# A Mamba-and-FFN layer: h split in its own layout and turned by DMA transposes instead of on TensorE

### Which function is being tuned?

```python
def _L0_ffn_ref(x, w_gate_up, w_proj):              # f
    wq_gu = ternary_quant(w_gate_up)                # [2048, 256]
    gu = jnp.einsum('bsd,hd->bsh', x, wq_gu)
    gate, up = jnp.split(gu, 2, axis=-1)
    h = jax.nn.silu(gate) * up                      # 1024 hidden features
    hn = rms_norm(h)
    wq_p = ternary_quant(w_proj)                    # [256, 1024]
    return jnp.einsum('bsh,dh->bsd', hn, wq_p)

def _L0_attn_ref(...):                              # s
    proj = hidden_states @ in_proj_w.T              # gate 512, xBC 768, dt 64
    ...
    xBC = jax.nn.silu(conv)                         # 4 taps along the sequence
    ...
    dt = jax.nn.softplus(dt + dt_bias)
    y = _ssd(x * dt[..., None], dt * A, Bm, Cm)     # 64 heads of 8, state 128
    y = y + D[None, None, :, None] * x
    hg = y * jax.nn.silu(gate)
    y = hg * jax.lax.rsqrt(mean(hg * hg) + EPS) * norm_w
    return y @ out_proj_w.T
```

### What does the change do?

The normalized h is no longer formed in fp32. ScalarE writes h * rstd straight as the fp16 high half (hhi) in h's own layout, tokens on the partitions, and VectorE forms h * rstd - hhi as the low half (hlo) in one instruction at the end of the tile, before the decays of the next tile (pre). SyncE then turns each half with one DMA transpose, [128 x 1024] fp16, into hhiT and hloT; the issue stands behind the row transfers of the next tile in its queue. TensorE's turn_h, ScalarE's casts and VectorE's two subtractions from PSUM are gone, and the down projection waits for both transposes (hT_in). TensorE does carry ahead of prepare, VectorE the first scaling ahead of the first half of h. The waits that guarded TB ahead of turn_h stand ahead of turn_y now. For the front work that the first batch does for the second one, a table of its own (FIRST, FIRST_DT) gives other places to the first three convolutions and the dt steps.

```diff
@@ -89,10 +89,20 @@
 DT_AT = {(1, 0): range(0, 2), (1, 1): range(2, 5), (1, 2): range(5, 9), (1, 3): range(9, 12)}
 
 
+FIRST = {(0, 1): [("conv", 0)], (1, 0): [("conv", 1)], (1, 2): [("conv", 2)]}
+FIRST.update({at: parts for at, parts in FRONT.items() if at[0] >= 2})
+FIRST_DT = {(0, 0): range(0, 2), (0, 3): range(2, 5), (1, 1): range(5, 7), (1, 3): range(7, 9), (2, 0): range(9, 12)}
+
+
+def places(b):
+
+    return FRONT if b > 0 else FIRST
+
+
 def parts_of(b, i, j):
 
     if b + 1 < BATCH:
-        yield from ((b + 1, part, k) for part, k in FRONT.get((i, j), []) if b > 0 or part not in EARLY)
+        yield from ((b + 1, part, k) for part, k in places(b).get((i, j), []))
     if b + 2 < BATCH:
         yield from ((b + 2, part, k) for part, k in FRONT.get((i - TPB, j), []))
 
@@ -103,9 +113,9 @@
     return [sum(p == kind for p, _ in USES[:max(n, 0)]) for kind in ("conv", "gate")]
 
 
-def before(kind, i):
-
-    return sum(part == kind for (tile, _), parts in FRONT.items() if 0 <= tile < i for part, _ in parts)
+def before(b, kind, i):
+
+    return sum(part == kind for (tile, _), parts in places(b).items() if 0 <= tile < i for part, _ in parts)
 
 
 START = [("turn_x", 0), ("dt", 0), ("gate", 0), ("gate", 1), ("weights", 0), ("gate", 2), ("gate", 3),
@@ -114,7 +124,6 @@
...
-EARLY = "turn_x", "dt", "gate"
@@ -239,7 +248,9 @@
         tf = sb("tf", [P, 2, 512])
         gjunk = sb("gjunk", [P, P])
         hh = sb("hh", [P, 2, HID])
-        h, hn = hh[:, 0, :], hh[:, 1, :]
+        h = hh[:, 0, :]
+        hsplit = hh[:, 1, :].bitcast(F16)
+        hhi, hlo = hsplit[:, 0:HID], hsplit[:, HID:2 * HID]
         hss = sb("hss", [P, 1])
         hv = sb("hv", [P, 1])
         hr = sb("hr", [P, 1])
@@ -266,8 +277,8 @@
             seg_ps seg_exp g_ps bnat_ps bnat_sb g_diag coef_sb y_init
             home_x home_g scr_in v0_in v1_in v2_in v3_in v4_in v_mask pre_v pre_p pre_s
             item_ps scaled y_sum state_decay state_new
-            gu_ps ffn_silu ffn_h h_sumsq h_var h_rstd h_norm
-            hT_ps hhi_sb hlo_sb ffn_ps ffn_out
+            gu_ps ffn_silu ffn_h h_sumsq h_var h_rstd
+            hhi_sb hlo_sb hT_in ffn_ps ffn_out
             hg_sb hg_sumsq hg_var hg_rstd hgT_ps hgT_sb mamba_ps mamba_out
             out_ready out_stored""".split()
         s = {n: sem(n) for n in names}
@@ -351,6 +362,14 @@
                             .then_inc(s[f"v{k}_in"], 16)
                         r += n
 
+            def turn_h(t):
+                sp.wait_ge(s["hlo_sb"], t + 1)
+                if t > 0:
+                    sp.wait_ge(s["ffn_ps"], t)
+                for half, turned in ((hhi, hhiT), (hlo, hloT)):
+                    sp.dma_start_transpose(turned[:].rearrange("p (c t) -> p c t", t=P), half)\
+                        .then_inc(s["hT_in"], 16)
+
             def store(t):
                 sp.wait_ge(s["out_ready"], t + 1)
                 sp.dma_start(out[bass.ds(t * P, P), :], at_tile(xall, t)).then_inc(s["out_stored"], 16)
@@ -359,6 +378,7 @@
             for t in range(TILES):
                 if t < TILES - 1:
                     spread_rows(t + 1, (t + 1) % TPB)
+                turn_h(t)
                 if t > 0:
                     store(t - 1)
             store(TILES - 1)
@@ -476,24 +496,13 @@
                 mm(SCAN[(i + 1) % 2][:], bnat[:, i, :], sst[:], start=True, stop=True).then_inc(s["item_ps"], 1)
 
 
-            def turn_h(t):
-                pe.wait_ge(s["h_norm"], t + 1)
-                for g in range(2):
-                    for j in range(4):
-                        c = 4 * g + j
-                        last = nc.tensor.transpose(TB[g][:, P * j:P * (j + 1)], hn[:, P * c:P * (c + 1)], ident)
-                    last.then_inc(s["hT_ps"], 1)
-
             def ffn_down(t):
-                n = 0
-                for g in range(2):
-                    pe.wait_ge(s["hlo_sb"], 2 * t + g + 1)
-                    for c in range(4 * g, 4 * g + 4):
-                        for half in (hhiT, hloT):
-                            last = mm(OB[:, 0:DM], half[:, P * c:P * (c + 1)],
-                                      wq[:, KT * 2 * HALVES + c // 2, DM * (c % 2):DM * (c % 2 + 1)],
-                                      start=n == 0, stop=n == 2 * HT - 1)
-                            n += 1
+                pe.wait_ge(s["hT_in"], 32 * t + 32)
+                for n in range(2 * HT):
+                    c = n // 2
+                    last = mm(OB[:, 0:DM], (hhiT, hloT)[n % 2][:, P * c:P * (c + 1)],
+                              wq[:, KT * 2 * HALVES + c // 2, DM * (c % 2):DM * (c % 2 + 1)],
+                              start=n == 0, stop=n == 2 * HT - 1)
                 last.then_inc(s["ffn_ps"], 1)
 
 
@@ -551,25 +560,17 @@
                         pe.wait_ge(s["conv_d"], b * NCH + NCH)
                         pe.wait_ge(s["gate_silu"], b * TPB + TPB)
                     elif more:
-                        pe.wait_ge(s["conv_d"], (b + 1) * NCH + before("conv", i))
-                        pe.wait_ge(s["gate_silu"], (b + 1) * TPB + before("gate", i))
+                        pe.wait_ge(s["conv_d"], (b + 1) * NCH + before(b, "conv", i))
+                        pe.wait_ge(s["gate_silu"], (b + 1) * TPB + before(b, "gate", i))
                     gate_up(b, i, 0)
+                    if i > 0:
+                        carry(b, i)
                     if t > 1:
                         pe.wait_ge(s["ffn_out"], t - 1)
                     elif t == 1:
                         pe.wait_ge(s["g_diag"], t + 1)
                     if i < TPB - 1:
                         prepare(b, i + 1)
-                    if i > 0:
-                        carry(b, i)
-                    if t > 0:
-                        if i == 0:
-                            pe.wait_ge(s["bnat_sb"], b + 1)
-                        elif i == 3 and more:
-                            pe.wait_ge(s["seg_exp"], (b + 1) * ROUNDS + len(DECAYS[0]))
-                        if i == 0 and more:
-                            pe.wait_ge(s["xlo_sb"], (b + 2) * KT)
-                        turn_h(t - 1)
                     if i == TPB - 1 and more:
                         pe.wait_ge(s["conv_out"], (b + 2) * NCH)
                         prepare(b + 1, 0)
@@ -583,6 +584,12 @@
                     stage(b, i, 2)
                     side(b, i, 0)
                     if t > 0:
+                        if i == 0:
+                            pe.wait_ge(s["bnat_sb"], b + 1)
+                        elif i == 3 and more:
+                            pe.wait_ge(s["seg_exp"], (b + 1) * ROUNDS + len(DECAYS[0]))
+                        if i == 0 and more:
+                            pe.wait_ge(s["xlo_sb"], (b + 2) * KT)
                         turn_y(t - 1)
                     if i < TPB - 1:
                         fold(b, i)
@@ -661,7 +668,6 @@
             pe.wait_ge(s["wo_scaled"], DIN // P)
             for b in range(BATCH):
                 sequence(b)
-            turn_h(TILES - 1)
             pe.wait_ge(s["ffn_out"], TILES - 1)
             ffn_down(TILES - 1)
             turn_y(TILES - 1)
@@ -730,7 +736,9 @@
             def norm_h(b, i):
                 t = b * TPB + i
                 act.wait_ge(s["ffn_h"], t * 2 + 2)
-                run(hn, h, ACT.Square, "h_sumsq", accum_out=hss[:])
+                if t > 0:
+                    act.wait_ge(s["hT_in"], 32 * t)
+                run(hh[:, 1, :], h, ACT.Square, "h_sumsq", accum_out=hss[:])
                 act.wait_ge(s["h_sumsq"], t + 1)
                 k = XS2 / HS2
                 run(hv[:], hss[:], ACT.Copy, "h_var", scale=k * k / HID / XS2 ** 2, bias=EPS32 * k * k)
@@ -738,12 +746,7 @@
             def scale_h(b, i):
                 t = b * TPB + i
                 act.wait_ge(s["h_rstd"], t + 1)
-                run(hn, h, ACT.Copy, "h_norm", scale=hr[:])
-
-            def split_h(t):
-                for g in range(2):
-                    act.wait_ge(s["hT_ps"], t * 2 + g + 1)
-                    run(hhiT[:, 512 * g:512 * (g + 1)], TB[g][:], ACT.Copy, "hhi_sb")
+                run(hhi, h, ACT.Copy, "hhi_sb", scale=hr[:])
 
             def norm_y(t):
                 act.wait_ge(s["hg_sb"], t + 1)
@@ -792,8 +795,6 @@
                     elif more:
                         act.wait_ge(s["item_ps"], b * N_ITEMS + item(i, "off"))
                         conv_silu(b + 1, CC)
-                    if t > 0:
-                        split_h(t - 1)
                     if i == TPB - 1 and more:
                         home_g(t + 1, 0)
                     half(b, i, 1)
@@ -856,7 +857,6 @@
                 run(wo[:, c, :], wo[:, c, :], ACT.Copy, "wo_scaled", scale=normw[:, c:c + 1])
             for b in range(BATCH):
                 sequence(b)
-            split_h(TILES - 1)
             ffn_out(TILES - 1, TILES - 1, True)
             norm_y(TILES - 1)
             turn_y(TILES - 1)
@@ -1085,10 +1085,9 @@
```

(20 more changed lines are left out.)

### What does the profiler show before the change?

The page is one execution under the profiler, slowest core; times in us unless marked ns, Lnnn a source line. Parts: engine busy times, 40 slices in busy tenths (PEclk is TensorE's granted clock), DMA queues, the critical chain, the costliest instruction groups (busy, mean ns, idle before and its releaser), DMA issues.

```text
span 434.5 us, 4946 instructions
## 1 busy us (share of the span) xinstructions
PE 362.2 (83%) x1508; PEld 209.5 (48%) x1508; DVE 311.1 (72%) x552; ACT 222.6 (51%) x413; POOL 170.9 (39%) x173
## 2 busy tenths in 40 slices
PE   1989582769939899998989898988989899999994
PEld 1543271225515556544444556545554566555553
DVE  3879999868785783759797783668896737668541
ACT  1688684143413858463434758363534766443442
POOL 1057657334042160606142340607061416366442
PEclk9999979798979999999999999999999999999999
DMA  7631604232314032322314031322323042333400
GB/s 234 203 94 48 195 30 123 85 120 74 113 44 128 25 113 82 100 93 92 103 46 135 26 124 59 119 77 87 108 84 111 32 126 100 131 128 110 138 27 24
DMA packets 22410, 42.25 MB, mean 97 GB/s; under 512 B 4208, under 2 KB 8944, under 8 KB 22256
## 3 DMA queue, kind: packets, MB, share of 16 engines
q1 hardware_dynamic: 22384, 41.94, 29.7%
HBM read 34.59 MB, written 7.34 MB: 97 GB/s over the span
## 4 chain that ended last, share of the span: by engine, by line
PE 48%; DVE 32%; issue 9%; ACT 8%; DMA 1%; POOL 0%; POOLq 0%; DVEq 0%; ACTq 0%
PE bank L466 14%; PE bank L446 8%; PE bank L397 8%; DVE ca L1022 5%; DVE bank L1067 4%; DVE vt L1062 3%; PE bank L509 3%; PE bank L431 3%; PE bank L493 3%; DVE hh L1086 2%; DVE vt L1166 2%; PE bank L476 2%; PE bank L391 2%; PE bank L384 2%; ACT ca L675 2%
## 5 line engine op out<-in xcount | busy, mean ns | idle before, releaser
L466 PE MATMUL bank<-vt 128*128 128x512 f32 x160 | 83.2, 618 | 19.8 <-DVE bank L1067 12.6
L1022 DVE SCALAR_TENSOR_TENSOR ca<-bank,convw,ca 128x511 f32<-128x511 f32 (+2 forms) x72 | 53.8, 748 | 23.3 <-ACT ca L675 21.3
L675 ACT ACTIVATE tf<-bank 128x512 f32<-128x512 f32 x32 | 19.1, 597 | 82.7 <-PE bank L446 82.7
L1067 DVE TENSOR_TENSOR bank<-bank,expo 128x512 f32<-128x512 f32 x60 | 41.7, 695 | 25.4 <-PE bank L466 25.4
L882 POOL TENSOR_TENSOR vt<-vt,expo 128x512 f32<-128x512 f32 x48 | 51.5, 1093 | 7.4 <-DMA vt<-scr 7.4
L446 PE MATMUL bank<-wq,xhi 128*128 128x512 bf16 x128 | 40.4, 399 | 15.0 <-DVE wq L1174 6.9
L899 POOL TENSOR_TENSOR xall<-xall,fout 128x256 f32<-128x256 f32 x16 | 16.5, 1031 | 91.6 <-DVE fout L1097 91.6
L871 POOL TENSOR_TENSOR hr<-hv,mhalf 128x1 f32<-128x1 f32 x16 | 8.6, 538 | 104.8 <-ACT hv L675 104.8
L466 PEld LDWEIGHTS bank<-vt 128*128 128x128 f32 x160 | 28.2, 193 | 43.4 <-issue 28.9
L397 PE MATMUL bank<-xnT,wi 128*128 128x512 f32 x96 | 45.5, 596 | 1.4 <-DVE ca L1022 0.9
L446 PE MATMUL bank<-wq,xlo 128*128 128x512 bf16 x128 | 40.7, 402 | 0.0
(11 more groups left out here) (101 smaller groups left out, 708.9 us busy)
## 6 DMA issues: line engine op xcount, KB each, us to landing
scr<-home SPq DMA_DIRECT2D x16, 320.0 KB, 2.2
vt<-scr SPq DMA_DIRECT2D x16, 250.0 KB
vt<-scr SPq DMA_DIRECT2D x16, 220.0 KB
vt<-scr SPq DMA_DIRECT2D x32, 100.0 KB
vt<-scr SPq DMA_DIRECT2D x16, 200.0 KB
hh<-in_wf SPq DMA_DIRECT2D x6, 512.0 KB, 3.8
vt<-scr SPq DMA_DIRECT2D x16, 187.5 KB
vt<-scr SPq DMA_DIRECT2D x32, 75.0 KB
```

What stands on the lines that cost most here:

```text
L466: last = mm(SCAN[i % 2][:], vt[:, i % 2, k, DIN:VCOLS], vt[:, i % 2, k, 0:DIN], start=i == 0 and k == 0, stop=k != 3, skip_group_check=True)
L675: nc.scalar.activation(out_ap, in_ap, func, **kw).then_inc(s[name], 1)
L1022: stt(ca[:, c % 2, sh:SEQ], src[:, 0:SEQ - sh], convw[:, c, tap:tap + 1], ca[:, c % 2, sh:SEQ], ALU.mult, ALU.add).then_inc(s[name], 1)
L1067: v.tensor_tensor(acc, acc, decay((b % 2) * TPB + i, E_SCALE + k), ALU.mult).then_inc(s["scaled"], 1)
```

### How fast was the old version?

| | before |
|---|---|
| time, median of 3 runs (lowest to highest) | 437.42 us (436.64 to 438.21) |
| the profiled execution: its time / its span | 436.27 us / 434.5 us |
| TensorE (PE) busy | 362.2 us, 83% |
| VectorE (DVE) busy | 311.1 us, 72% |
| ScalarE (ACT) busy | 222.6 us, 51% |
| GpSimd (POOL) busy | 170.9 us, 39% |
| chain of waits that ended last | PE 48%, DVE 32%, issue 9%, ACT 8%, DMA 1% |
| scan stage matmuls (L466) | 160 pieces, 83.2 us busy, 19.8 us idle before, 12.6 of it for DVE L1067 |
| DVE L1086, hh<-tf,bank (half of h) | 32 of 683 ns |

### What did the forecast say?

The prediction took TensorE as nearly full, with VectorE close behind, where the change acts. Its terms summed as 437.4 - 11 + 2 - 1 + 2.5 = about 430 us, with a range of 422 to 445 us.

### What happened to the run time?

New time over old: 1.0484, so slower.

The changed kernel takes 457.58 us (median of 4 runs, 456.92 to 461.83) against 437.05 us before in the same comparison: a ratio of 1.0484, 95% interval 1.0448 to 1.0520. It is 20 us slower, and the forecast was 430 us.

A forecast was written before the change was run, and what follows sets the result against it.

The forecast's parts named there:

- TensorE's freed work and the earlier scaling give about 11 us: 15 steady tiles: transposes of h removed, scaling ahead of the tf product; 0.6 us or 0.9 us per tile, about 11 us.
- The subtraction at the end of the tile costs 2 us: VectorE's subtraction of about 1.3 us, now ahead of the next tile's decays, gives back 2 us in all.
- The transposes take 4 to 6 us and fit: Two 256 KB DMA transposes per tile: 4 to 6 us, within about 7 us open before the down projection.
- The end comes 2.5 us later: At the kernel's end nothing hides the DMA transposes, so the last down projection comes some 2.5 us later.
- The first batch's new places give 1 us: The better spread of front work in the first batch gains 1 us.
- The way to the other side: Transposes much slower than plain copies, 2 us late in all 15 tiles, delaying row transfers: about 457 us; slower given 0.29.

### Why was the prediction wrong?

**The main cause.** The 20 us come in two parts of about equal size, and a gain of 11 us that should have stood against them did not come. VectorE's subtraction of the low half, moved to the end of the tile, costs some 10 us by its place: without the transposes the kernel took 448.7 us with it there (1.0227 of the time before) and 437.1 us (1.0007) with the same work at the places of the kernel before. The two DMA transposes cost some 11 us more: ratio 1.0484 to the kernel before with them and 1.0227 without. The saved TensorE work brought no gain: those 437.1 us stand against 436.8 for the kernel before on the same chip.

**"TensorE's freed work and the earlier scaling give about 11 us."** This step failed first. The prediction saw that in its tile the transposes alone gain nothing, since TensorE waits 1.42 us for VectorE's scaling ahead of the first scan stage all the same. But it let the whole tile come forward with that scaling, by 0.6 us, and took 0.9 us for the other tiles, because TensorE is nearly full (21.91 of 24 us in one tile): 11 us over 15 tiles. The same tile shows VectorE at 19.84 of 24 us, and the third stage waits for VectorE's mask, the end of a VectorE chain that a shorter TensorE list does not shorten. With TensorE's transposes gone and the subtractions at their old places that stage began at 230.87 us, before it was 230.88. TensorE's busy time between the second and the eleventh down projection fell by 8.1 us, and its idle time rose by 10.1, 6.8 of it in waits for VectorE's masks. Part of this is VectorE's own: without its input in PSUM the subtraction takes 945 ns for 512 columns at these places where it took 683, about 8 us in all, and how much TensorE's free time would be worth without that was not measured. But even with the transposes gone and the subtraction cut to 8 of 1024 columns the kernel took 431.2 us against 438.1 before, some 6 us less. So 11 us were not to be had. That the first scaling comes forward by 0.6 us was right (0.48 us measured), but nothing of it was left at the third stage.

**"The subtraction at the end of the tile costs 2 us."** The mechanism was named and mis-sized: 2 us against 10 for the place, and 16 for the whole subtraction, measured by cutting it from 1024 to 8 columns (1.0227 to 0.9858 of the time before). The 2 us are the length of the subtraction in one or two of the 16 tiles. The chain from the end of the tile (decays, masks, output product, next tile's first product, scaling) is the one that releases TensorE's first stage, and the subtraction was put at its head: in one middle tile of the changed kernel TensorE waited 2.89 us there, and 1.42 in the kernel before. In the kernel before, the first of the two subtractions of 0.68 us ran while TensorE did a stage for which VectorE then had to wait another 0.69 us, and both stood behind the first scaling.

**Part of that cost is TensorE's clock.** In the changed kernel's tile where TensorE waited 2.89 us, the stage behind the wait took 2.05 us, at a granted clock of 0.50; with a wait of 1.42 us in the kernel before it took 1.10, and with 1.70 us, with the subtraction at its old places, also 1.10. The kernel without the transposes and with the subtraction at the end of the tile shows it too: a stretch of 10 us with such a wait, the one behind it, and then its whole middle (us, busy of PE, PEld, DVE, ACT, POOL, granted clock, DMA share, GB/s):

```profile
224.00:234.00 10.00, 7.10 (x23) 3.06 (x22) 8.28 (x15) 0.87 (x2) 5.38 (x5) 0.83 0.16 51
234.00:244.00 10.00, 10.00 (x40) 5.38 (x39) 5.97 (x10) 4.41 (x10) 2.62 (x4) 1.00 0.42 135
```

```profile
135.40:359.80 224.40, 194.38 (x770) 108.12 (x769) 153.07 (x275) 109.71 (x196) 75.44 (x79) 0.96 0.26 84
```

The middle of the kernel with the subtraction at the old places, same columns:

```profile
131.40:349.30 217.90, 187.41 (x769) 105.66 (x768) 162.03 (x284) 109.62 (x196) 86.91 (x82) 1.00 0.26 87
```

The same matmuls are busy 7.0 us longer at a mean clock of 0.96 (full speed, 2.4 GHz, with stretches at half of it, 1.2 GHz), and that is the whole difference of 6.5 us between these middles: TensorE's waits for VectorE's scalings and masks add up to 15.0 us in the one and 15.5 in the other. Not their sum but their length differs, up to 2.9 us against 1.7. In the last batch the clock is full in both, and of the 2.7 us there 2.6 are longer waits. The other 4.0 us between these two executions lie ahead of the second down projection and were not taken apart.

That the longer wait brings the clock down is a pattern, not a rule. The same wait one batch later, in the changed kernel and in the kernel without the transposes:

```profile
329.06 1.10 PE L486 MATMUL bank<-vt 128*128 128x512 f32 x2 [2.89 <-DVE bank L1067]
```

```profile
329.47 2.05 PE L477 MATMUL bank<-vt 128*128 128x512 f32 x2 [2.90 <-DVE bank L1061]
```

The tile with it lasted 23.7 us at a granted clock of 1.00 in the first and 26.7 us at 0.87 in the second. This tile alone makes the middle of the kernel without the transposes the longer one, by 2.5 us. With the subtraction cut to 8 columns the clock fell once in the middle too, behind waits of 1.33 and 0.47 us. What decides it in the single case stays open.

**"The transposes take 4 to 6 us and fit."** In the middle (from the second down projection to the eleventh) they do: no down projection waited for a landing there, and the middle took 221.9 us with them and 224.4 without. Their size was right too, 1.3 us of issue for the first and 3.2 us from the issue of the second to its landing, 4.5 us in all. What failed is the step from one middle tile to all. In the last batch (from the eleventh down projection to the fifteenth) the tiles lasted 15 to 16 us before and have no front work to hide anything in. SyncE's queue there holds 9.1 us of row transfers, 2.2 us for the copy to DRAM, stores, and now the transposes in series, whose issue took 4.4 us in one tile and 5.4 in the next where it had been 2.6 in the middle, and the row transfers and the transposes meet on the DMA engines (share 0.71 between 385 and 410 us). Without the transposes the last batch and the end were 11.3 us shorter. All 12.7 us that the down projections waited for a landing lie there: 7.3 us in three tiles of the last batch, the rest ahead of the last down projection. How much of it is the queue's order and how much the slow transposes stays open: issuing them from ScalarE's queue made the kernel slower still (469.6 us), the landing took up to 7.8 us, and no run had the order changed and nothing else.

**"The end comes 2.5 us later."** It was right in kind and a little small: the end came out 4.1 us longer than before, and 4.7 longer than without the transposes.

**"The first batch's new places give 1 us."** Nothing of it can be seen: a ratio of 1.0505 (1.0462 to 1.0549) with the old places, 1.0484 (1.0448 to 1.0520) with the new ones. The intervals are too wide to rule out 1 us.

**The way to the other side** was priced at 457 us, which is what was measured, but the agreement is luck. It had the transposes slower than plain copies and the row transfers held up behind them, which is so in the last batch and worth some 11 us and not 30. It wanted landings late in all 15 tiles, and they were late in four; it kept 10 us of gain, which did not come; and it saw no cost in VectorE's order.

### What carries over to other kernels?

Taking work from the busiest engine can pay nothing where another engine's chain ends at the same releases: look, release by release, for the wait that would end last once the work is gone, and do not multiply one tile's reading by all. Work moved within an engine's list is priced by what stands behind it there: the same subtraction cost 10 us less behind the scalings than at the end of the tile, and there it still cost some 6 us more than 8 of its columns did. A DMA in place of an engine's work is to be checked in the shortest tiles, where its queue and the DMA engines have the least room, and it also dictates when its source must be ready: with the subtraction late the complete kernel took 466.2 us, worse than early.

### What was not expected of the hardware?

A DMA transpose of 128 x 1024 fp16 (256 KB) occupied SyncE's queue for 1.28 to 1.34 us in a middle tile and landed 3.2 us after its issue (median), where a plain 320 KB transfer landed after 2.2 us. In the last batch the second of a pair held the queue for up to 4.10 us. Issued from ScalarE's queue, so that the page counts them apart, the transposes moved 155 GB/s for their share of the 16 DMA engines, the plain transfers 313. The Trainium skill's "Advanced Engine Details and Errata", section "X-Bar Transpose (TRN2)", calls transposes as fast as regular DMAs, with 350 to 400 GB/s expected. This case's traces do not agree, for transfers of this size.

VectorE's subtraction of 512 columns took 683 ns with one input in PSUM (kernel before) and 945 ns on average with both inputs in SBUF, in the kernel without transposes that has it at the old places, where GpSimd works beside it; GpSimd's products on the gathered rows (vt<-vt,expo) went from 1093 to 1332 ns. At the end of the tile, in the changed kernel, 1024 columns with both inputs in SBUF took 1329 ns, 665 for 512, and GpSimd's products 1101. So the slowing comes with the change only where GpSimd works at the same time. The Trainium skill's "SBUF — State Buffer", section "Who interferes with whom", says that a VectorE instruction with two SBUF inputs contends with a GpSimd one that reads SBUF; the traces agree.
